# Moving the skip term of a state-space loop from VectorE to ScalarE, and two units of the last step past each other

## The chip, the cores and the metric

The kernel runs on one core of a Trainium2 chip. The metric is the device time of one execution in microseconds (us). The core has five engines with a program of their own each: TensorE (PE in the profile, its weight loads PEld), VectorE (DVE), ScalarE (ACT), GpSimd (POOL) and SyncE (SP, which issues DMAs). They meet only through semaphores: an engine waits until a semaphore has reached a value, and what stands behind the wait in its program waits too.

## The reference, cut to what matters

Three blocks are added to a residual stream of 1024 tokens by 512 channels: cross-attention, a state-space layer, a mixture of experts. The change lies in the state-space layer:

```python
xz = x @ W_in;  xe, z = split(xz)                  # 1024 channels each
xc = silu(causal_conv4(xe))
dt_raw, Bm, Cm = split(xc @ W_xproj)
dt = softplus(dt_raw @ W_dt + b_dt)
state = state * dec_t + (dt_t * x_t) * B_t         # one step after another
y_t = einsum('bhdn,bn->bhd', state, C_t)
y = y + xh * D_skip                                # the skip term
y = y * silu(z)
y = layernorm(y) * ln_g + ln_b
return y @ W_out
```

## The kernel before, in words

All arithmetic is in f32. The 1024 tokens are 8 tiles of 128 tokens (two sequences of 64 each); the 1024 inner channels lie as 8 groups (`MC`) of 128 partitions, so that a full tile of the layer is 128 partitions by 1024 elements. The state recurrence is cut into chunks of 8 tokens (`Q = 8`). Inside a chunk, the contribution of a token to the one j places later is formed for the distances j = 0 to 7 (`inside_chunks`). Distance 0 writes `y` as a product of `v` and a weight; each later distance forms the moved `v` ("moved"), the product into `tmp`, and adds `tmp` to `y` ("summed"). Each instruction of this sequence waits for the one before it through the semaphore `s_chain`. After distance 7, `skip` adds the term `xc * D_skip` to `y` in 8 instructions, one for each group of channels.

Every engine runs a `step(t)` for t = 0 to 7, written out by hand in program order. In step t the engines finish tile t and prepare tiles t+1 and t+2:

- **TensorE, step t:** transposes of the next input, `left_at_chunk_end(t)` (L1190), `chunk_updates(t)` (L1211), two of four groups of the input projection of tile t+2 (L1100), a unit of the shared expert at place 1 (down product L1291, up product L1309), `states_transposed(t)` (L1224), a unit at place 2, `from_states(t)` (L1234), `pairs(t+1)` (L1174) with the unit at place 3, `mean(t)` (L1246), `projection_x(t+2)`, a unit at place 4, `output(t)` (L1255), the variance (L1266), the unit at place 5, the other projections, the transposed input of the expert block (L1273), the router (L1280). The units exist only in steps 2 to 7; step 4 and step 7 have six, the others five.
- **ScalarE, step t:** copies out of PSUM for those products: L1467 and L1473, L1396 with four activations of L1401 each for the projections, the unit's Silu (L1461), the copies of the transposed states (L1482, four of them, for which `from_states` waits through `s_sT`), then the decays (L1445), the pair weights (L1451, for which distance 0 waits) and further activations.
- **VectorE, step t:** distances 6 and 7 of tile t, `skip(t)` (L1676), `offset_added` (L1696), softplus, `states` (L1687, L1689, which wait for the copies L1473), running sums, the convolution (L1609), `gated` (L1700 to L1702, waits for `from_states`), distance 0 of tile t+1 (L1656), the unit's product at place 3 (L1746), distance 1 (L1664, L1671, L1672), `centred` (L1721, for which `output` waits), distances 2 to 5 with variance, output (L1731) and the expert block's input (L1593) between them, then distances 6 and 7 where the next step is the last, and the unit's product at place 5.
- **GpSimd, step t:** products of the decays, the pairs, the two inverse roots.

Tile 0 has its distances and its skip term ahead of the loop. The last step has no tile to prepare. The expert block follows behind a barrier of all engines.

```python
                    chain(t, nc.vector.tensor_tensor(four(y[q], 0), four(v[0], 0), weight(0), ALU.mult))
```

is the whole arithmetic of distance 0 before.

Of the kernel before, what the change touches and what calls it, by code (L numbers as in the profile page):

```python
# [20 lines left out]
ALU = mybir.AluOpType  # L21
ACT = mybir.ActivationFunctionType
AX = mybir.AxisListType

P = 128
# [5 lines left out]
NT = N // P  # L31
# [6 lines left out]
MC = C // P  # L38
NS = 16
Q = 8  # L40
# [725 lines left out]
def state_space(nc, d, c, sb, sem, ps, xres, w_in_a, s_w_in, xf_d, xfp, logits, s_xf_d, s_zero_d, load_ahead, a):  # L766
# [105 lines left out]
    s_c0 = sem("B_conv_first")  # L872
    s_conv = sem("B_conv")
    s_xc = sem("B_xc")
    s_pr_mm = sem("B_pr_mm")
    s_pr = sem("B_pr")
    s_bt_mm = sem("B_bt_mm")
# [29 lines left out]
    s_sT = sem("B_sT")  # L907
    s_y2 = sem("B_y2")
    s_y = sem("B_y")
    s_ysum = sem("B_ysum")  # L910
    s_mean = sem("B_mean")
    s_yc = sem("B_yc")
    s_sq = sem("B_sq")
    s_sqsum = sem("B_sqsum")
    s_vcol = sem("B_vcol")
    s_out = sem("B_out")
    s_xf = sem("B_xf")
# [72 lines left out]

    N_W = 16 * 4

    OWN_F, OWN_C, OWN_B = 2 * MC + 3, 2 * Q - 1 + MC, 2 * (Q - 2) + 3

    def gpsimd(pool):
        def cleared():
# [79 lines left out]
    def tensor(pe):  # L1076
# [161 lines left out]
        def mean(t, q):  # L1238

            pe.wait_ge(s_y, t + 1)  # L1240
            of = y[q]
            if t in SUMMED:
                pe.wait_ge(s_ysum, 2 * SUMMED.index(t) + 2)
                of = ysum
            for m in range(of.shape[1]):
                mm = nc.tensor.matmul(ps[:, B_OUT, 0:P], c["ones_over_c"][:], of[:, m, :], start=(m == 0),  # L1246
                                      stop=(m == of.shape[1] - 1))
            mm.then_inc(s_mean, 1)

        def output(t, q):  # L1250

            pe.wait_ge(s_gain, MC)
            pe.wait_ge(s_yc, t + 1)
            for m in range(MC):
                mm = nc.tensor.matmul(ps[:, B_OUT, :], y[q][:, m, :], w_out[:, m, :], start=(m == 0), stop=(m == MC - 1))  # L1255
            mm.then_inc(s_out, 1)
            if t + 2 < NT:

                pe.wait_ge(s_pr, 6 * t + 18)
            pe.wait_ge(s_sq, t + 1)  # L1260
            of = sq
            if t in SUMMED:
                pe.wait_ge(s_sqsum, 2 * SUMMED.index(t) + 2)
                of = sqsum
            for m in range(of.shape[1]):
                mm = nc.tensor.matmul(ps[:, B_VAR, 0:1], of[:, m, :], c["ones_over_c"][:, 0:1], start=(m == 0),  # L1266
                                      stop=(m == of.shape[1] - 1))
            mm.then_inc(s_vcol, 1)
# [96 lines left out]
    def scalar(act):  # L1365
# [24 lines left out]
        def projections_in(t, q, parts):  # L1390
            for j in parts:
# [11 lines left out]
                else:  # L1403
                    nc.scalar.activation(zs[q][:, 4 * j - 8:4 * j - 4, :].rearrange("p m t -> p (m t)"), src,
                                         ACT.Silu).then_inc(s_xz, 1)

        def convolved(t, q):
            act.wait_ge(s_conv, MC * t + MC)
            nc.scalar.activation(xc[q][:], xc[q][:], ACT.Silu).then_inc(s_xc, 1)
# [43 lines left out]
        def shared(t, place):  # L1453
            n = unit.get((t, place))
            if n is None:
                return
            act.wait_ge(s_up, n + 1)
            if n > 1:

                act.wait_ge(s_dn, n - 1)  # L1460
            nc.scalar.activation(hT[n % 2][:], ps[:, B_UP, 0:PT], ACT.Silu).then_inc(s_sl, 1)  # L1461
# [14 lines left out]
        def states_transposed(t):  # L1476
            if t == 0:

                act.wait_ge(a.s_done, NT)
            for j in range(4):  # L1480
                act.wait_ge(s_sT_mm, 4 * t + j + 1)
                nc.scalar.copy(stT[:, j // 2, (j % 2) * 512:(j % 2 + 1) * 512], ps[:, B_ST[j], :]).then_inc(s_sT, 1)  # L1482
# [19 lines left out]
        def step(t, q, more, more2):  # L1502
            if more2:
                input_transposed(t + 2)
            if not more:
                shared(t, 0)
            left_at_chunk_end(t)
            if more:
                shared(t, 0)
            chunk_updates(t)  # L1510
            if more2:
                act.wait_ge(s_chain, OWN_C * (t + 1))
                projections_in(t + 2, q, [0, 1])
            shared(t, 1)
            states_transposed(t)
            shared(t, 2)
            if more2 and t >= 2:
                convolved(t + 2, q)
            if more:
                decays(t + 1)  # L1520
                pair_weights(t + 1)
            if more2 and t < 2:
                convolved(t + 2, q)
            shared(t, 3)
            if more2:
                projection_x(t + 2)
            if t < 2:
                squares(t, q)
            if more2:
                magnitudes(t + 2)  # L1530
            if t >= 2:
                squares(t, q)
            shared(t, 4)
            if more2:
                softplus(t + 2)
            shared(t, 5)
            if more2:
                projections_in(t + 2, q, [2])
            ffn_input_transposed(t)
            if more2:  # L1540
                projections_in(t + 2, q, [3])
            router(t)
# [6 lines left out]
    def vector(dve):  # L1549
# [15 lines left out]
        def chain(t, *instructions):  # L1565
            for ins in instructions:
                ins.then_inc(s_chain, 1)
            done["chain"] += len(instructions)
            dve.wait_ge(s_chain, OWN_C * t + done["chain"])

        def back(t, *instructions):
            for ins in instructions:
# [69 lines left out]
        def inside_chunks(t, q, distances, parts=("moved", "summed")):  # L1642
            def weight(j):

                return cbw[:, j, :].rearrange("p (k t) -> p k t", t=Q).unsqueeze(1)[:, :, :, j:Q].to_broadcast(
                    [P, MC, NK, Q - j])

            def four(t, j):
                return t[:].rearrange("p m (k t) -> p m k t", t=Q)[:, :, :, j:Q]

            for j in distances:
                if j == 0:
                    done["chain"] = 0
                    dve.wait_ge(s_v, 8 * t + 1)
                    dve.wait_ge(s_cbw, t + 1)
                    chain(t, nc.vector.tensor_tensor(four(y[q], 0), four(v[0], 0), weight(0), ALU.mult))  # L1656
                    dve.wait_ge(s_dec, 8 * t + 8)
                    continue
                if "moved" in parts:
                    new, old = v[j % 2], v[(j - 1) % 2]  # L1660
                    if j >= 2:

                        dve.wait_ge(s_vend, 8 * t + j - 1)
                    nc.vector.tensor_tensor(chunks(new)[:, :, j:Q], chunks(dec)[:, :, j:Q],  # L1664
                                            chunks(old)[:, :, j - 1:Q - 1], ALU.mult).then_inc(s_v, 1)
                if "summed" in parts:
                    dve.wait_ge(s_v, 8 * t + j + 1)
                    if t == 0:

                        dve.wait_ge(a.s_f1_mm, NT)  # L1670
                    chain(t, nc.vector.tensor_tensor(four(tmp, j), four(v[j % 2], j), weight(j), ALU.mult))  # L1671
                    chain(t, nc.vector.tensor_tensor(chunks(y[q])[:, :, j:Q], chunks(y[q])[:, :, j:Q],  # L1672
                                                     chunks(tmp)[:, :, j:Q], ALU.add))
# [24 lines left out]
        def gated(t, q):  # L1698
            dve.wait_ge(s_y2, t + 1)
            back(t, nc.vector.tensor_tensor(flat(v[1]), flat(prod[q]), banks(0, 2), ALU.mult))  # L1700
            back(t, nc.vector.tensor_tensor(y[q][:], y[q][:], v[1][:], ALU.add))
            nc.vector.tensor_tensor(y[q][:], y[q][:], zs[q][:], ALU.mult).then_inc(s_y, 1)  # L1702
            if t in SUMMED:
                dve.wait_ge(s_y, t + 1)
                groups_summed(t, st[:, 0:4, 0:P], y[q], s_ysum)

        def groups_summed(t, room, of, s_sum):
            n = 2 * SUMMED.index(t)
            nc.vector.tensor_tensor(room, of[:, 0:4, :], of[:, 4:8, :], ALU.add).then_inc(s_sum, 1)
            dve.wait_ge(s_sum, n + 1)  # L1710
            nc.vector.tensor_tensor(room[:, 0:2, :], room[:, 0:2, :], room[:, 2:4, :], ALU.add).then_inc(s_sum, 1)

        def squares_summed(t):
            if t in SUMMED:
                dve.wait_ge(s_sq, t + 1)
                groups_summed(t, st[:, 4:8, 0:P], sq, s_sqsum)

        def centred(t, q):
            dve.wait_ge(s_mean, t + 1)
# [16 lines left out]
        def ffn_input(t):  # L1736
            if t > 0:
                dve.wait_ge(s_xf_d, 16 * t)
            normalise(2, xf, t, s_xf)
# [36 lines left out]
        def step(t, q, more, more2):  # L1776
            if 0 < t < NT - 1:
                inside_chunks(t, q, range(FIRST_PAIRS + 1, Q))
            if t > 0:
                skip(t, q)  # L1780
            offset_added(t)
            if more:
                softplus(t + 1)
# [32 lines left out]
            if more:  # L1816
                inside_chunks(t + 1, 1 - q, [FIRST_PAIRS], ["summed"])
            ffn_input(t)
            if more and not more2:
                inside_chunks(t + 1, 1 - q, range(FIRST_PAIRS + 1, Q))  # L1820
            shared(t, 5)

        def last():
            shared_added(1)
# [877 lines left out]
```

## The time and the profile before

| what | us |
|---|---|
| median of 3 runs (1494.54 to 1495.18) | 1494.71 |
| the profiled execution's own time | 1496.75 |
| its span, from the first to the last instruction | 1495.0 |
| its state-space loop, from step 0's offset on VectorE to the expert block's first product | 383.4 to 879.05 |

The profiled execution took 2.04 us more than the median. Times in the rows below are us from the start of its span. A row of the timeline gives start, duration, engine, line and operation, names and shapes, the count of instructions merged into the row and, in brackets, the time for which the engine sat idle before it and what ended the wait. A row of the stretches gives, for each engine, the busy time and the count of instructions, and then the clock granted to TensorE as a share of full speed (1.00 is 2.4 GHz, 0.50 is 1.2 GHz).

### The profile page before, as it was taken

How to read it: one execution, taken by the hardware profiler on the slowest of the kernel's cores; microseconds unless marked ns; L12 is line 12 of the kernel's file. 1: busy time of each engine (PE TensorE's matmuls, PEld its weight loads, DVE VectorE, ACT ScalarE, POOL GpSimd, SP SyncE). 2: the span in 40 equal slices, each digit the busy share in tenths (PEclk: the TensorE clock that was granted, in tenths of full speed). 3: DMA queues.
4: the chain of work that ended last, by engine and by line, in shares of the span. 5: the costliest groups of instructions: out<-in, count | busy, mean ns of one | idle time of the engine just before them, and what ended most of it. 6: DMA issues, size and time to landing. Idle time of an engine off the chain costs nothing. (4 is left out here: it accounts for less than half of the span.)

```text
span 1495.0 us, 20871 instructions
## 1 busy us (share of the span) xinstructions
PE 1422.0 (95%) x8112; PEld 1063.7 (71%) x8112; DVE 707.9 (47%) x1470; ACT 385.8 (26%) x812; POOL 266.9 (18%) x379
## 2 busy tenths in 40 slices
PE   8899999998798999999989989999999999999998
PEld 4556665676677878777776768567868878778776
DVE  0245544549988887678767336511112121121124
ACT  1111221265545544444531210001111111111110
POOL 2011111214244151313324002310000000000003
PEclk9999999999697999999999999999999999999999
DMA  9733327400100122221232349655577577686734
GB/s 368 270 143 113 113 113 279 158 1 1 43 8 1 43 71 64 71 65 50 86 121 77 92 176 339 220 205 214 216 269 288 194 291 258 225 290 229 257 124 161
DMA packets 129888, 235.73 MB, mean 158 GB/s; under 512 B 8203, under 2 KB 40971, under 8 KB 125206
## 3 DMA queue, kind: packets, MB, share of 16 engines
q1 hardware_dynamic: 121846, 214.21, 40.0%
q0 software_dynamic: 4864, 15.21, 2.9%
q10 hardware_dynamic: 3104, 5.31, 1.0%
q8 instruction: 48, 0.79, 0.2%
q14 instruction: 26, 0.21, 0.0%
HBM read 217.34 MB, written 18.94 MB: 158 GB/s over the span
## 5 line engine op out<-in xcount | busy, mean ns | idle before, releaser
L2346 PEld LDWEIGHTS psC<-C_hTs,C_w 128*128 128x128 f32 x1536 | 209.3, 190 | 6.7 <-issue 6.7
L2346 PE MATMUL psC<-C_hTs,C_w 128*128 128x160 f32 x1536 | 212.1, 300 | 0.0
L2552 DVE TENSOR_TENSOR C_hTs<-C_sl,psC 128x160 f32<-128x160 f32 x128 | 41.1, 321 | 209.8 <-ACT C_sl L2422 209.8
L2354 PE MATMUL psC<-C_w,C_hTs 128*128 128x512 f32 x256 | 114.1, 598 | 0.9 <-DVE C_hTs L2552 0.8
L1100 PE MATMUL psAB<-arena,w_in_a 128*128 128x128 f32 x768 | 109.1, 279 | 1.4 <-ACT arena L1473 1.2
L2422 ACT ACTIVATE C_sl<-psC 128x160 f32<-128x160 f32 x128 | 38.9, 304 | 266.0 <-PE psC L2346 193.9
L2275 POOL DMA_INDIRECT C_gathered<-expert_rows,C_slot_i x16 | 16.7, 1046 | 478.6 <-DMA expert_rows<-C_gathered 474.0
L1100 PEld LDWEIGHTS psAB<-arena,w_in_a 128*128 128x128 f32 x768 | 97.7, 194 | 4.8 <-ACT arena L1473 2.2
L341 PEld LDWEIGHTS psAB<-arena 128*128 128x128 f32 x768 | 88.1, 192 | 14.0 <-issue 7.1
L341 PE MATMUL psAB<-arena 128*128 128x128 f32 x768 | 92.6, 278 | 2.1 <-ACT arena L522 1.4
L2354 PEld LDWEIGHTS psC<-C_w,C_hTs 128*128 128x128 f32 x256 | 47.3, 190 | 55.6 <-issue 54.6
L2557 DVE COPY C_gathered<-psC 32x512 f32<-32x512 f32 x16 | 10.9, 679 | 145.9 <-PE psC L2361 145.9
L2346 PEld LDWEIGHTS psC<-C_hTs,w_in_a 128*128 128x128 f32 x512 | 69.8, 190 | 6.8 <-issue 5.9
L2346 PE MATMUL psC<-C_hTs,w_in_a 128*128 128x160 f32 x512 | 71.7, 301 | 0.8 <-ACT C_hTs L2414 0.8
L1291 PE MATMUL psAB<-arena 128*128 128x512 f32 x128 | 65.3, 635 | 4.8 <-DVE arena L1746 2.7
L1046 POOL TENSOR_TENSOR arena<-arena,ones 128x128 f32<-128x128 f32 x64 | 58.3, 911 | 54.5 <-DVE arena L1664 54.5
L522 ACT COPY arena<-psAB 128x512 f32<-128x512 f32 x56 | 31.6, 588 | 123.6 <-PE psAB L334 81.6
L1309 PE MATMUL psAB<-xfp,arena 128*128 128x256 f32 x256 | 60.1, 384 | 0.0
L1309 PE MATMUL psAB<-arena 128*128 128x256 f32 x256 | 59.5, 384 | 0.0
L1309 PEld LDWEIGHTS psAB<-arena 128*128 128x128 f32 x256 | 48.7, 192 | 13.3 <-issue 6.8
L1255 PE MATMUL psAB<-arena 128*128 128x512 f32 x128 | 56.4, 593 | 1.7 <-DVE arena L1721 1.7
L1043 POOL TENSOR_TENSOR arena<-arena 128x128 f32<-128x128 f32 x56 | 57.1, 1019 | 0.0
(283 smaller groups left out, 2351.7 us busy)
## 6 DMA issues: line engine op xcount, KB each, us to landing
C_w<-in_ew SPq DMA_DIRECT2D x48, 1024.0 KB, 9.4
C_w<-in_ew SPq DMA_DIRECT2D x16, 2048.0 KB, 10.8
arena<-in_sw SPq DMA_DIRECT2D x96, 256.0 KB, 3.4
arena<-in_ctxT SPq DMA_DIRECT2D x16, 1024.0 KB, 7.0
arena<-in_ctx SPq DMA_DIRECT2D x16, 1024.0 KB, 7.0
w_in_a<-in_ew SPq DMA_DIRECT2D x16, 1024.0 KB, 7.2
C_w<-in_sw SPq DMA_DIRECT2D x8, 1024.0 KB, 15.8
C_w<-in_sw SPq DMA_DIRECT2D x3, 2048.0 KB, 13.2
```

The lines of the kernel that those rows point to most:

```text
L341: mm = nc.tensor.matmul(ps[:, bank, m * P:(m + 1) * P], w[:, k, m * P:(m + 1) * P], src[:, k, :], start=(k == 0), stop=(k == KD - 1))
L522: nc.scalar.copy(flat(dst), ps[:, bank, :]).then_inc(s_out, 1)
L1043: nc.gpsimd.tensor_tensor(pch[:, :, j:j + 1], pch[:, :, j - 1:j], dch[:, :, j:j + 1], ALU.mult).then_inc(s_prod, 1)
L1046: nc.gpsimd.tensor_tensor(vend[:].rearrange("p m (k t) -> p (m k) t", t=Q)[:, :, Q - 1 - j:Q - j], v[j % 2][:].rearrange("p m (k t) -> p ( ...
L1100: mm = nc.tensor.matmul(ps[:, banks[j], a * P:(a + 1) * P], w_in[k][:, m * P:(m + 1) * P], xmT[:, k, :], start=(k == 0), stop=(k == KD - 1))
L1255: mm = nc.tensor.matmul(ps[:, B_OUT, :], y[q][:, m, :], w_out[:, m, :], start=(m == 0), stop=(m == MC - 1))
L1291: mm = nc.tensor.matmul(ps[:, B_DOWN + i, :], hT[n % 2][:, i * P:(i + 1) * P], w2r[n % 2][:], start=(n % UN == 0), stop=(n % UN == UN - 1))
L1309: mm = nc.tensor.matmul(ps[:, B_UP, a * PT:(a + 1) * PT], w13r[n % 2][:, a, k, :], xfp[n // UN][:, k, :], start=(k == 0), stop=(k == KD - 1))
L2346: mm = nc.tensor.matmul(ps[:, 2 + m % 3, a * CAP:(a + 1) * CAP], w_of(q, a, k, m), xsT[q][:, k, :], start=(k == 0), stop=(k == KD - 1))
L2354: mm = nc.tensor.matmul(ps[:, 5 + q, :], eT[q][:, m, 0:P], w2[q][:, m, :], start=(m == 0), stop=(m == MH - 1))
L2422: nc.scalar.activation(sl[m % 2][:, 0:CAP], ps[:, 2 + m % 3, 0:CAP], ACT.Silu).then_inc(s_esl, 1)
L2552: nc.vector.tensor_tensor(eT[q][:, m, :], sl[m % 2][:, 0:CAP], ps[:, 2 + m % 3, CAP:2 * CAP], ALU.mult).then_inc(s_e, 1)
```

## The change

Four things change.

1. For tiles 1 to 7 `skip` on VectorE is gone (tile 0 keeps it). In step t, ScalarE forms the term of tile t+1 in a new function `skips`, 8 activations `Identity` of 128x128 with a scale per partition that write `y`. It stands between the unit's Silu at place 1 and the copies of the transposed states.
2. Distance 0 of tiles 1 to 7 writes its product to `tmp`, waits for `s_skip`, and adds `tmp` to `y` in one more VectorE instruction over 128x1024.
3. In step 6 VectorE's product of the unit at place 5 stands ahead of distances 6 and 7 of tile 7 and no longer behind them.
4. The counts of `s_chain` follow, and two semaphores of the group sums become one (`s_sum`), with the same waits.

```diff
+        def skips(t, q):
+            act.wait_ge(s_xc, t + 1)
+            if t == 1:
+
+                act.wait_ge(a.s_z3, NT)
+            else:
+
+                act.wait_ge(s_out, t - 1)
+            for m in range(MC):
+                nc.scalar.activation(y[q][:, m, :], xc[q][:, m, :], ACT.Identity,
+                                     scale=chan[:, m, 6:7]).then_inc(s_skip, 1)
...
             if more2:
-                act.wait_ge(s_chain, OWN_C * (t + 1))
+                act.wait_ge(s_chain, chains(t + 1))
                 projections_in(t + 2, q, [0, 1])
             shared(t, 1)
+            if more:
+                skips(t + 1, 1 - q)
             states_transposed(t)
...
-                    chain(t, nc.vector.tensor_tensor(four(y[q], 0), four(v[0], 0), weight(0), ALU.mult))
+                    if t == 0:
+                        chain(t, nc.vector.tensor_tensor(four(y[q], 0), four(v[0], 0), weight(0), ALU.mult))
+                    else:
+                        chain(t, nc.vector.tensor_tensor(four(tmp, 0), four(v[0], 0), weight(0), ALU.mult))
+                        dve.wait_ge(s_skip, MC * t)
+                        chain(t, nc.vector.tensor_tensor(y[q][:], y[q][:], tmp[:], ALU.add))
                     dve.wait_ge(s_dec, 8 * t + 8)
...
-            if t > 0:
-                skip(t, q)
+            done["chain"] = 0
             offset_added(t)
...
             ffn_input(t)
+            shared(t, 5)
             if more and not more2:
                 inside_chunks(t + 1, 1 - q, range(FIRST_PAIRS + 1, Q))
-            shared(t, 5)
```

## Rows read from the trace of the kernel before

**Rows 1.** The page, busy time and share of the span by engine.

```profile
PE 1422.0 (95%) x8112; PEld 1063.7 (71%) x8112; DVE 707.9 (47%) x1470; ACT 385.8 (26%) x812; POOL 266.9 (18%) x379
```

**Rows 2.** The chain that ended last in order of time, its start.

```profile
879.05 8.83 PE psC L2310 x32
```

**Rows 3.** Stretches, steps 0 and 3: busy PE, PEld, DVE, ACT, POOL, then PEclk.

```profile
383.40:436.00 52.60, 45.95 (x318) 40.03 (x316) 49.56 (x87) 26.30 (x49) 23.09 (x29) 0.85 0.13 36
...
554.36:620.70 66.34, 64.40 (x410) 51.12 (x409) 52.69 (x95) 30.84 (x57) 20.40 (x27) 1.00 0.21 64
```

**Rows 4.** Timeline of step 0, ScalarE, TensorE and VectorE.

```profile
394.99 2.07 ACT L1482 COPY arena<-psAB 128x512 f32<-128x512 f32 x4
...
397.11 5.57 PE L1234 MATMUL psAB<-B_cd,arena 128*128 128x64 f32 x32 [1.52 <-ACT arena L1482]
...
403.40 1.22 DVE L1700 TENSOR_TENSOR arena<-arena,psAB 128x1024 f32<-128x1024 f32 x1
...
414.78 7.10 PE L1255 MATMUL psAB<-arena 128*128 128x512 f32 x16 [0.53 <-DVE arena L1721]
```

**Rows 5.** Timeline of step 1, VectorE and TensorE.

```profile
442.30 0.43 DVE L1687 TENSOR_TENSOR arena<-arena 128x256 f32<-128x256 f32 x1 [1.95 <-ACT arena L1473]
...
452.72 6.47 PE L1234 MATMUL psAB<-B_cd,arena 128*128 128x64 f32 x32 [2.28 <-ACT arena L1482]
...
459.23 1.22 DVE L1700 TENSOR_TENSOR arena<-arena,psAB 128x1024 f32<-128x1024 f32 x1 [1.54 <-PE psAB L1234]
...
470.61 7.11 PE L1255 MATMUL psAB<-arena 128*128 128x512 f32 x16 [1.13 <-DVE arena L1721]
```

**Rows 6.** Timeline, four instructions that give prices.

```profile
352.83 2.45 ACT L1375 ACTIVATE arena<-ones,arena 128x128 f32<-128x128 f32 x8 [2.84 <-PE psAB L442]
...
551.55 2.78 DVE L1676 SCALAR_TENSOR_TENSOR arena<-arena 128x128 f32<-128x128 f32 x8
...
585.01 1.23 DVE L1701 TENSOR_TENSOR arena<-arena 128x1024 f32<-128x1024 f32 x1
...
787.51 1.55 DVE L1702 TENSOR_TENSOR arena<-arena 128x1024 f32<-128x1024 f32 x1
```

**Rows 7.** Stretches at the lower clock, columns as in rows 3.

```profile
398.80:402.70 3.90, 3.90 (x21) 3.78 (x20) 3.83 (x15) 0.58 (x3) 0.00 (x0) 0.50 0.00 0
...
453.40:459.20 5.80, 5.80 (x30) 5.68 (x29) 4.25 (x16) 3.01 (x9) 0.00 (x0) 0.50 0.00 1
...
815.20:822.10 6.90, 5.21 (x10) 2.88 (x11) 4.77 (x13) 0.17 (x1) 1.05 (x2) 0.51 0.31 100
```

**Rows 8.** Timeline of step 3, VectorE, ScalarE and TensorE.

```profile
561.71 0.42 DVE L1687 TENSOR_TENSOR arena<-arena 128x256 f32<-128x256 f32 x1 [3.00 <-ACT arena L1473]
...
573.75 2.06 ACT L1482 COPY arena<-psAB 128x512 f32<-128x512 f32 x4
...
580.04 3.68 PE L1234 MATMUL psAB<-B_cd,arena 128*128 128x64 f32 x32
...
591.81 0.42 DVE L1746 TENSOR_TENSOR arena<-arena,psAB 128x256 f32<-128x256 f32 x1 [0.50 <-ACT arena L1461]
...
593.70 1.98 PE L1291 MATMUL psAB<-arena 128*128 128x512 f32 x4
...
600.65 7.03 PE L1255 MATMUL psAB<-arena 128*128 128x512 f32 x16
```

**Rows 9.** Timeline of step 6 into step 7, VectorE, TensorE and ScalarE.

```profile
792.85 0.42 DVE L1746 TENSOR_TENSOR arena<-arena,psAB 128x256 f32<-128x256 f32 x1 [0.50 <-ACT arena L1461]
...
793.51 1.88 PE L1291 MATMUL psAB<-arena 128*128 128x512 f32 x4
...
815.72 0.17 ACT L1500 COPY logits<-psAB 128x16 f32<-128x16 f32 x1 [1.30 <-PE psAB L1280]
...
816.85 0.42 DVE L1746 TENSOR_TENSOR arena<-arena,psAB 128x256 f32<-128x256 f32 x1
...
817.37 3.75 PE L1291 MATMUL psAB<-arena 128*128 128x512 f32 x4 [1.69 <-issue]
```

More of the change, by code:

```diff
@@ L874, in state_space @@
     s_xc = sem("B_xc")
+    s_skip = sem("B_skip")
     s_pr_mm = sem("B_pr_mm")
@@ L909, in state_space @@
     s_y = sem("B_y")
-    s_ysum = sem("B_ysum")
     s_mean = sem("B_mean")
@@ L913, in state_space @@
     s_sq = sem("B_sq")
-    s_sqsum = sem("B_sqsum")
+    s_sum = sem("B_group_sum")
     s_vcol = sem("B_vcol")
@@ L991, in state_space, with chains @@
     N_W = 16 * 4
-    OWN_F, OWN_C, OWN_B = 2 * MC + 3, 2 * Q - 1 + MC, 2 * (Q - 2) + 3
+    OWN_F, OWN_B = 2 * MC + 3, 2 * (Q - 2) + 3
+    def chains(t):
+        return 2 * Q * t + (MC - 1 if t > 0 else 0)
     def gpsimd(pool):
@@ L1242, in mean @@
             if t in SUMMED:
-                pe.wait_ge(s_ysum, 2 * SUMMED.index(t) + 2)
+                pe.wait_ge(s_sum, 4 * SUMMED.index(t) + 2)
                 of = ysum
@@ L1262, in output @@
             if t in SUMMED:
-                pe.wait_ge(s_sqsum, 2 * SUMMED.index(t) + 2)
+                pe.wait_ge(s_sum, 4 * SUMMED.index(t) + 4)
                 of = sqsum
@@ L1568, in chain @@
             done["chain"] += len(instructions)
-            dve.wait_ge(s_chain, OWN_C * t + done["chain"])
+            dve.wait_ge(s_chain, chains(t) + done["chain"])
         def back(t, *instructions):
@@ L1704, in gated, with groups_summed @@
                 dve.wait_ge(s_y, t + 1)
-                groups_summed(t, st[:, 0:4, 0:P], y[q], s_ysum)
-        def groups_summed(t, room, of, s_sum):
-            n = 2 * SUMMED.index(t)
+                groups_summed(4 * SUMMED.index(t), st[:, 0:4, 0:P], y[q])
+        def groups_summed(n, room, of):
             nc.vector.tensor_tensor(room, of[:, 0:4, :], of[:, 4:8, :], ALU.add).then_inc(s_sum, 1)
@@ L1715, in squares_summed @@
                 dve.wait_ge(s_sq, t + 1)
-                groups_summed(t, st[:, 4:8, 0:P], sq, s_sqsum)
+                groups_summed(4 * SUMMED.index(t) + 2, st[:, 4:8, 0:P], sq)
         def centred(t, q):
```

## The prediction

> **What bounds the kernel now.** I read the page first: TensorE is busy for 95% of the span, though part of that is waiting at a lower clock [rows 1]. The chain that ended last begins at 879.05, behind the barrier after the loop [rows 2], so the 616 us after it can only be moved as a block: whatever the change does must show in the end of the loop. The stretches by step come next, since the loop has two kinds of steps. In step 3, TensorE is busy for 64.4 of 66.3 us and at full clock; VectorE is busy for 52.7. In step 0, where the units of the shared expert are missing, it is the other way round: VectorE 49.6 of 52.6, TensorE 46.0, and the mean clock is 0.85 [rows 3]. So a term of VectorE or ScalarE can cost or give time in steps 0 and 1, and at the seam of step 6 and step 7; in steps 2 to 5 it must first eat a cover. The timelines then show who releases whom, step by step.
>
> **Prices.** Eight `Identity` activations of 128x128 with a scale per partition exist already: 2.45 us from the first start to the last end. Consecutive activations overlap by about 0.1 us, so I take 2.35 for what stands behind them, bounds 2.3 and 2.45. The removed skip took 2.78 us on VectorE. The added addition reads two tensors of 128x1024 in the scratch memory and writes one, as L1701 does: 1.23, with the gap 1.25; the longest row of that shape is 1.55 [rows 6]. VectorE thus has 1.53 us less per tile, but 1.25 more early in a step and 2.78 less late in it. Where these sit matters, not their sum. The Trainium skill ("ScalarE: Activation LUTs", Rules for kernel authors) sends a multiplication to VectorE rather than ScalarE; the rows disagree for this form, 2.45 against 2.78, so nothing in the sum hangs on it.
>
> **Step 0.** ScalarE's copies L1482 start at 394.99 straight behind the projections' activations, with no idle mark, and TensorE's `from_states` (L1234) starts at 397.11 after 1.52 us of idling for exactly these copies [rows 4]. The eight activations are put in front of the copies, with nothing to hide them: L1234 starts at 397.11 + 2.35 = 399.46. The clock had fallen to 0.50 at 398.80, in the middle of it: 1.69 us ran at full clock, the other 3.88 at half [rows 4, 7]. At full clock the whole takes 3.68 [rows 8], so 1.99 us' worth took 3.88, a factor 1.95; started behind the fall it takes 3.68 x 1.95 = 7.2 and ends at 406.6. `gated` on VectorE (L1700) started at 403.40 with no idle, so it slips by 3.2; were the duration still 5.57, by 1.7. I take 3.2, since the fall stands in the trace ahead of the new start and more idling does not speak for a later fall. Then distance 0 has its addition, 1.25, and `output` on TensorE (L1255) had idled 0.53 for `centred`, which lies behind it [rows 4]: all of it passes on. Behind L1255 TensorE leads to the end of the step, and VectorE's saved 2.78 comes after that; it only lengthens the 1.95 us for which `states(1)` already waits on L1473 [rows 5]. Sum 4.45, bounds 2.95 and 4.95 (addition at 1.55 plus gap, activations at 2.45).
>
> **Step 1.** The same two places. L1234 had idled 2.28 for the copies; VectorE had idled 1.54 for L1234 and TensorE 1.13 for `centred` [rows 5]. Here even the 2.35 passes whole. L1234 took 6.47, of it 5.80 at half clock [rows 5, 7]; wholly at half it takes 7.1 to 7.2, another 0.7. With the addition 2.35 + 0.7 + 1.25 = 4.3, bounds 3.6 and 4.7.
>
> The Trainium skill ("TensorE: Matmul & The Clock Gate", What's actually happening) says that the throttled clock is the default and that activity releases it. The rows show such falls behind sparse stretches, and by that rule the longer idling makes no start of L1234 faster; by it the sum of the two steps is the same 8.75 that the rows give, and it alone speaks against the low ends 2.95 and 3.6.
>
> **Steps 2 to 5.** I cost both parts at nothing, and name the covers with step 3's rows. The activations now push L1482 from 573.75 to 576.1, its end to 578.2; L1234 starts at 580.04, behind the unit at place 2, a cover of 1.9 us. The addition delays the unit's product (L1746) at place 3 by 1.25 - 0.50 = 0.75, to an end at 593.0; the down product (L1291) that needs it starts at 593.70, a cover of 0.7. `centred` slips by the same 0.75 and would end at 598.7, and `output` starts at 600.65 [rows 8]. If a cover were gone, each would cost its excess, at most 0.5 per step. Nor is there a gain: `states` waits 3.00 us for L1473 directly after where the skip was [rows 8]; the saved 2.78 makes that 5.8. The wait for `s_skip` is free: the activations end some 13 us before distance 0.
>
> **Step 6 and its seam with step 7.** `skips(7)` is again under the unit at place 2. But the unit's product at place 3 would end at 794.04 rather than 793.27, and L1291 started at 793.51 with no other wait: loss 0.6 [rows 9]. After that, waits for the variance swallow the rest of the addition. At the seam, TensorE is ready at 815.9, behind the copy of the logits (815.72 + 0.17), but L1291 starts only at 817.37, when the product at place 5, which stood behind distances 6 and 7 and ended at 817.27, is done. Moved ahead of them it ends near 814.2: gain 1.42 [rows 9]. The clock was at half from 815.2 to 822.1; of this TensorE worked from 817.37 on, 4.7 us, and half of that, 2.35, was lost to the clock [rows 7, 9]. Whether 0.27 us of idling in place of 1.69 keeps the clock up, no row shows; bounds 0 and 2.35, taken half-way, 1.2. Distances 6 and 7 end about 1.2 us later than before, which the unit at step 7's place 0 covers. Sum -(1.42 + 1.2 - 0.6) = -2.0, bounds -0.8 and -3.2. Step 7 itself has only waits for TensorE and ScalarE and moves as a block.
>
> **The sum.** 4.45 + 4.3 - 2.0 = 6.75. The span goes from 1495.0 to 1501.75, the profiled execution's time from 1496.75 to 1503.5; that execution stood 2.04 above the median, so the median goes to 1494.71 + 6.75 = 1501.5. All ends together: 2.95 + 3.6 - 3.2 = 3.35 and 4.95 + 4.7 - 0.8 = 8.85, that is 1498.1 to 1503.6.
>
> **The rivals.** First, faster: VectorE paces every step, and each tile is 1.53 us shorter: 7 x 1.53 = 10.7, to 1484.0. VectorE's share in step 0 speaks for it [rows 3], the waits of `states` for L1473 (1.95 in step 1, 3.00 in step 3) against it. It decides only where that wait is under 1.53 us and the addition's 1.25 is not on the way to `output`. Second, no change: ScalarE's eight activations are covered in steps 0 and 1 after all (they would run while TensorE still transposes the states, and L1234 would start as before), and only the additions cost: 2 x 1.25 - 2.0 = 0.5, to 1495.2. Against it: the copies carry no idle mark ahead of them [rows 4], so there is no room. Third, slower still: the wait ahead of L1255 grows and the clock falls under it too; the 7.1 us [rows 4, 5] would become about twice that. Once: 1501.5 + 7 = 1508.5. For it speaks that each step already has a fall behind a sparse stretch; against it, L1255 ran at full clock after waits of 0.53 and 1.13, and new waits there grow by less than the addition's length.
>
> **How the numbers follow.** About 0.2%, 3.0 us, is what a measurement of this kernel can tell from no change. Forecast 0.74 (slower; a twentieth of it falls under 3.0 us), no change 0.12, slower still 0.08, faster 0.06. So slower 0.78, within 0.2% 0.15, faster 0.07 with a small share for a seam that gives all and steps that lose less. The likeliest time is 1501.5. The forecast's own range holds 0.74; downwards it is taken to the second rival at 1495.2, and the top stays at the bounds' 1503.6, rounded to 1504: together some 0.82.
>
> **What the profile after would show.** Eight activations of about 0.39 us each directly ahead of L1482's successor in every step; `from_states` in steps 0 and 1 starting 2.3 us later against the projections and lasting near 7.1 at 0.50; `output` there waiting for `centred` still; step 0 near 57.0 and step 1 near 60.1 long where they were 52.6 and 55.8; steps 3 to 5 within 0.3 us of before, with the wait ahead of `states` near 5.8; TensorE's wait at the seam near 0.3 instead of 1.69. Wrong I would be by a cover of 0.7 us that breaks in steps 2 to 5, by `from_states` not being what `gated` waits for in step 0, or by the clock: if it rises earlier in steps 0 and 1, the loss falls by up to 2 us.

## The result, and the profile after

The changed kernel takes 1508.03 us (median of 4 runs, 1507.10 to 1508.09), the kernel before 1494.95 beside it (1494.54 to 1495.92): a ratio of 1.0085, 95% interval 1.0068 to 1.0103. It is slower by 13.1 us where 6.75 were predicted. The profiled executions, 1508.06 and 1496.75, lie 11.3 apart; that is the sum which the rows below have to give.

The page after, its busy times by engine, and the first link of the chain behind the barrier:

```profile
PE 1427.8 (95%) x8112; PEld 1067.5 (71%) x8112; DVE 702.8 (47%) x1421; ACT 401.6 (27%) x868; POOL 285.8 (19%) x379
```

```profile
890.38 8.83 PE psC L2332 x32
```

VectorE lost 5.1 us of work [rows 1] and the kernel still became slower. The expert block starts at 890.38, 11.33 later [rows 2]: all of the difference lies in the loop, and the block moved as a whole.

The stretches of steps 0, 1 and 3 and then of the two places in steps 0 and 1 where the clock matters (columns as in rows 3; the granted clock is the third figure from the end):

```profile
383.70:439.96 56.26, 47.35 (x304) 40.93 (x303) 48.02 (x80) 27.13 (x54) 22.30 (x26) 0.80 0.11 34
439.96:503.46 63.50, 53.65 (x330) 45.83 (x330) 48.59 (x80) 31.56 (x61) 24.59 (x28) 0.76 0.01 5
566.39:632.70 66.31, 64.37 (x410) 51.09 (x409) 52.21 (x88) 33.03 (x65) 23.56 (x28) 1.00 0.19 60
399.40:406.90 7.50, 7.03 (x33) 6.91 (x33) 4.33 (x16) 2.75 (x9) 0.00 (x0) 0.50 0.00 0
...
419.90:423.20 3.30, 3.24 (x4) 1.52 (x5) 3.20 (x4) 1.00 (x1) 2.44 (x2) 0.50 0.00 0
...
481.70:488.10 6.40, 6.06 (x7) 2.52 (x8) 6.19 (x8) 1.06 (x1) 4.49 (x4) 0.50 0.01 3
```

Step 3 is 66.31 long, as before (66.34) [rows 3]. These stretches end at VectorE's next offset, which the missing skip brings about 2.8 us forward; so step 0 is only 3.66 longer, and the delay on TensorE is read from the timelines. The mean clock of step 0 fell from 0.85 to 0.80. The first of the short stretches is `from_states`, which lay partly at half clock before [rows 7] and now lies there wholly. The other two are new: half clock under `output`.

The timeline of step 0, ScalarE, TensorE and VectorE in turn:

```profile
395.44 2.45 ACT L1421 ACTIVATE arena<-arena 128x128 f32<-128x128 f32 x8
397.78 2.04 ACT L1499 COPY arena<-psAB 128x512 f32<-128x512 f32 x4
...
399.87 7.09 PE L1239 MATMUL psAB<-B_cd,arena 128*128 128x64 f32 x32 [4.00 <-ACT arena L1499]
...
407.00 1.22 DVE L1724 TENSOR_TENSOR arena<-arena,psAB 128x1024 f32<-128x1024 f32 x1 [3.23 <-PE psAB L1239]
...
413.01 1.22 DVE L1680 TENSOR_TENSOR arena<-arena 128x1024 f32<-128x1024 f32 x1
...
418.61 1.21 DVE L1744 TENSOR_TENSOR arena<-arena,psAB 128x1024 f32<-128x1024 f32 x1
...
419.96 8.78 PE L1260 MATMUL psAB<-arena 128*128 128x512 f32 x16 [1.89 <-DVE arena L1744]
```

and of step 1, VectorE and TensorE:

```profile
449.08 0.42 DVE L1711 TENSOR_TENSOR arena<-arena 128x256 f32<-128x256 f32 x1 [4.20 <-ACT arena L1490]
...
461.58 7.09 PE L1239 MATMUL psAB<-B_cd,arena 128*128 128x64 f32 x32 [4.59 <-ACT arena L1499]
...
468.70 1.22 DVE L1724 TENSOR_TENSOR arena<-arena,psAB 128x1024 f32<-128x1024 f32 x1 [4.22 <-PE psAB L1239]
...
482.04 10.16 PE L1260 MATMUL psAB<-arena 128*128 128x512 f32 x16 [2.40 <-DVE arena L1744]
```

Read against rows 4 and 5, step 0 adds up so: `gated` (L1724) starts 3.60 later, of it 0.30 that the loop already began later; `output` (L1260) starts 5.18 later, so 1.58 came between the two, where the addition (L1680) stands; and `output` takes 8.78 instead of 7.10, another 1.68. Its end is 6.86 later. Step 1: `from_states` 8.86 later, which is 2.00 more than those 6.86; 0.62 for its duration (7.09 for 6.47); 1.95 between `gated` and `output`; 3.05 for `output` itself (10.16 for 7.11). Its end is 14.48 later.

Step 3 (VectorE's wait ahead of `states`, ScalarE, TensorE), 14.48 later than before in its `from_states` [rows 8]:

```profile
576.20 0.43 DVE L1711 TENSOR_TENSOR arena<-arena 128x256 f32<-128x256 f32 x1 [4.88 <-ACT arena L1490]
...
588.08 2.43 ACT L1421 ACTIVATE arena<-arena 128x128 f32<-128x128 f32 x8
590.42 2.01 ACT L1499 COPY arena<-psAB 128x512 f32<-128x512 f32 x4
...
594.52 3.68 PE L1239 MATMUL psAB<-B_cd,arena 128*128 128x64 f32 x32
...
607.24 0.42 DVE L1769 TENSOR_TENSOR arena<-arena,psAB 128x256 f32<-128x256 f32 x1
608.18 1.98 PE L1296 MATMUL psAB<-arena 128*128 128x512 f32 x4
```

From step 1's end to step 6 nothing is added: 14.48 in step 3, 14.47 in step 6 (795.56 for 781.09, shown next). The copies end at 592.43, 2.1 ahead of `from_states`; the unit's product at place 3 ends at 607.66, 0.5 ahead of the down product. The covers held.

TensorE in step 6 before, its `from_states`, and then in the changed kernel the same, place 3 and the seam:

```profile
781.09 3.68 PE L1234 MATMUL psAB<-B_cd,arena 128*128 128x64 f32 x32
```

```profile
795.56 3.68 PE L1239 MATMUL psAB<-B_cd,arena 128*128 128x64 f32 x32
...
808.60 1.98 PE L1296 MATMUL psAB<-arena 128*128 128x512 f32 x4 [0.45 <-DVE arena L1769]
...
830.99 1.98 PE L1296 MATMUL psAB<-arena 128*128 128x512 f32 x4 [0.26 <-ACT logits L1517]
```

Place 3 comes 15.09 later than in rows 9, so 0.62 was lost there. At the seam the wait is 0.26 instead of 1.69, and the down product takes 1.98 instead of 3.75: the clock does not fall. `from_states` of step 7 is 11.33 later (853.38 for 842.05), so step 6 and the seam gave back 14.47 - 11.33 = 3.14. 6.86 + 7.62 - 3.14 = 11.34.

### The profile page after: what moved, and what is told of

Its sections match the earlier page's. It is cut to its first block and busy times, and to the rows that moved or that the text cites. A ratio compares the mean times of both kernels' runs of the same rounds, so it can differ in the third digit from the quotient of the medians.

```text
span 1506.3 us, 20891 instructions
## 1 busy us (share of the span) xinstructions
PE 1427.8 (95%) x8112; PEld 1067.5 (71%) x8112; DVE 702.8 (47%) x1421; ACT 401.6 (27%) x868; POOL 285.8 (19%) x379
## 5 line engine op out<-in xcount | busy, mean ns | idle before, releaser
L1051 POOL TENSOR_TENSOR arena<-arena,ones 128x128 f32<-128x128 f32 x64 | 62.4, 974 | 54.8 <-DVE arena L1688 54.8
L1260 PE MATMUL psAB<-arena 128*128 128x512 f32 x128 | 61.1, 634 | 4.3 <-DVE arena L1744 4.3
L1314 PE MATMUL psAB<-xfp,arena 128*128 128x256 f32 x256 | 60.1, 384 | 0.0
```

Source lines behind the costliest of these rows:

```text
L1051: nc.gpsimd.tensor_tensor(vend[:].rearrange("p m (k t) -> p (m k) t", t=Q)[:, :, Q - 1 - j:Q - j], v[j % 2][:].rearrange("p m (k t) -> p ( ...
L1314: mm = nc.tensor.matmul(ps[:, B_UP, a * PT:(a + 1) * PT], w13r[n % 2][:, a, k, :], xfp[n // UN][:, k, :], start=(k == 0), stop=(k == KD - 1))
```

## The experiments

Twelve kernels ran on the chip. Each median stands beside runs of the kernel before on the same chip (1494.90, 1495.30 and 1495.26 for the three groups of four). The last column is taken from the profiled execution: the start of step 3's `from_states` less the 580.04 of before [rows 8]. It holds what steps 0 to 2 cost, without the seam; for the changed kernel it is +14.48. The first kernel changes nothing ahead of that point and reads +0.44, the sixth nothing in steps 0 and 1 and reads +0.72, which is about the column's uncertainty. Part of that is the start of the loop, VectorE's first offset, which lies between 383.1 and 384.2 in these traces (383.40 before), and at 385.00 in e7's: 1.60 of e7's 3.47 is there before the loop begins.

| run | median us (range) | ratio to before [95%] | step 3 |
|---|---|---|---|
| e1_seam | 1492.08 (1490.92 to 1494.85) | 0.9983 [0.9974, 0.9993] | +0.44 |
| e2_acts_only | 1501.39 (1499.47 to 1504.41) | 1.0048 [1.0031, 1.0065] | +5.03 |
| e3_acts_behind | 1501.07 (1498.13 to 1502.16) | 1.0033 [1.0020, 1.0045] | +7.37 |
| e4_warm_output | 1504.38 (1503.26 to 1505.68) | 1.0064 [1.0048, 1.0081] | +12.26 |
| e5_centred_first | 1504.75 (1504.28 to 1505.64) | 1.0062 [1.0045, 1.0079] | +11.05 |
| e6_tiles_3_to_7 | 1492.74 (1491.73 to 1494.18) | 0.9981 [0.9971, 0.9990] | +0.72 |
| e7_reordered | 1493.57 (1492.24 to 1495.19) | 0.9987 [0.9978, 0.9997] | +3.47 |
| e8_seam_warm | 1492.91 (1488.76 to 1493.42) | 0.9977 [0.9967, 0.9986] | -0.21 |
| e9_half_fill | 1488.48 (1487.42 to 1495.51) | 0.9961 [0.9947, 0.9976] | -2.78 |
| e10_two_fill | 1501.68 (1500.39 to 1502.21) | 1.0040 [1.0025, 1.0054] | +10.30 |
| e11_order_only | 1493.00 (1489.81 to 1496.72) | 0.9987 [0.9976, 0.9998] | +1.36 |
| e12_both_mended | 1497.02 (1496.62 to 1500.94) | 1.0021 [1.0011, 1.0032] | +3.12 |

### One part alone

**e1_seam**, the kernel before with the third part of the change and no other:

```diff
             ffn_input(t)
+            shared(t, 5)
             if more and not more2:
                 inside_chunks(t + 1, 1 - q, range(FIRST_PAIRS + 1, Q))
-            shared(t, 5)
```

> The kernel before with one part of the change alone: VectorE's product of the unit at place 5 ahead of distances 6 and 7 in step 6. Theory (the change loses in steps 0 and 1 and wins at the seam of steps 6 and 7): faster by 1.4 us, the wait that goes, and by up to 2.3 more where the clock holds; 1491.2 to 1493.5, and the unit's down product at the seam lasts 1.98 in place of 3.75. Rival (the profiled gain at the seam came from the skip that VectorE no longer does in step 6 and 7, not from the move): no change, 1495.

Measured: 2.8 us less by the medians. In its trace step 6's `from_states` to step 7's takes 57.11 (before 60.96, the changed kernel 57.82). The move gives 3.85, near the 3.7 that its theory gave at most; the changed kernel gains 0.71 less, of it the 0.62 at place 3.

**e2_acts_only**, the kernel before with ScalarE's activations at the place of the change; VectorE keeps distance 0 and the skip term, so that the activations' results are overwritten and cost only their time:

```diff
             shared(t, 1)
+            if more:
+                skips(t + 1, 1 - q)
             states_transposed(t)
```

> The kernel before with the eight activations added on ScalarE at the place of the change, in all steps; VectorE keeps its skip, waits for the activations, and overwrites what they wrote, so the output is the same. Theory: the activations alone delay the product from the states in steps 0 and 1 by 2.4 each and put it wholly at the lower clock, 3.2 + 3.0 on the path: 1501; with the clock falling under the output product as well (1.7 + 3.05) up to 1506. Rival (the addition on VectorE is what costs, the activations are covered): under 1 us, 1495 to 1496.

Measured: 6.5 us more by the medians, 5.03 in the trace. TensorE in steps 0 and 1:

```profile
399.43 7.09 PE L1234 MATMUL psAB<-B_cd,arena 128*128 128x64 f32 x32 [4.09 <-ACT arena L1494]
...
417.94 7.11 PE L1255 MATMUL psAB<-arena 128*128 128x512 f32 x16 [0.83 <-DVE arena L1736]
...
475.64 7.10 PE L1255 MATMUL psAB<-arena 128*128 128x512 f32 x16 [0.68 <-DVE arena L1736]
```

`output` is 3.16 later in step 0 and 5.03 in step 1, and no clock falls under it: 7.11 and 7.10. This part of the change behaves as predicted in step 0; in step 1 it adds 1.87 where the prediction's terms give 3.05.

**e3_acts_behind**, the changed kernel with the activations moved behind the copies, so that only the additions are left in the way:

```diff
-            if more:
-                skips(t + 1, 1 - q)
             states_transposed(t)
+            if more:
+                skips(t + 1, 1 - q)
```

> The changed kernel with the eight activations behind the four copies of the transposed states on ScalarE, in all steps, so that the copies wait for nothing new. Theory: what is left is the addition, 1.6 + 2.0 in steps 0 and 1, less 3.1 at the seam: 1495.5; the output products last 7.1. Rival (the addition makes the longer wait that lets the clock fall under the output product): 1.7 + 3.05 more, 1500.

Measured: 6.2 more by the medians although the seam is in it, 7.37 in the trace. TensorE in steps 0 and 1:

```profile
397.27 6.16 PE L1239 MATMUL psAB<-B_cd,arena 128*128 128x64 f32 x32 [1.75 <-ACT arena L1499]
...
416.43 9.98 PE L1260 MATMUL psAB<-arena 128*128 128x512 f32 x16 [2.38 <-DVE arena L1744]
...
476.45 8.80 PE L1260 MATMUL psAB<-arena 128*128 128x512 f32 x16 [3.55 <-DVE arena L1744]
```

The theory's 1495.5 failed and the rival's 1500 held: the additions alone make a wait of 2.38 and 3.55 us ahead of `output`, and `output` takes 2.9 and 1.7 us more. So it is the additions that bring the new fall, not the activations.

### The clock under `output`

**e4_warm_output** and **e10_two_fill** are the changed kernel with four, or two, products into a bank that nothing reads at that time, ahead of the wait of `output`:

```diff
+            if t < 2:
+                pe.wait_ge(s_gain, MC)
+                for m in range(4):        # e10: range(2)
+                    nc.tensor.matmul(ps[:, 5, :], c["ones_over_c"][:], w_out[:, m % MC, :], start=True, stop=True)
             output(t, q)
```

> The changed kernel with four products of 128x512 on TensorE ahead of its wait for the centred tile, in steps 0 and 1, into a bank that nothing reads in these steps: they only fill the idle 1.9 and 2.4 us. Theory (the clock falls under the output product because of the sparse stretch ahead of it): the output products last 7.1 in place of 8.8 and 10.2, the kernel gets faster than the changed one by 4 to 4.8 us, 1503.3. Rival (the lower clock there is set by the stretch further back, the product from the states): no change, 1508.

> The changed kernel with two filling products of 128x512 (1.8 us, by four in 3.6 us) instead of four ahead of output's wait in steps 0 and 1. Theory (the clock falls under output because TensorE stands still for 1.9 and 2.4 us ahead of it): output takes 7.1 us in both steps without being delayed, some 4.7 us less than the changed kernel, about 1503.3, and one less than with four. Rival (two do not hold the clock): output at 8.8 and 10.2 us as in the changed kernel, about 1508.

Measured: with four, `output` takes 7.03 in both steps and the median falls by 3.65; with two it falls by 6.35. TensorE in e10, steps 0 and 1:

```profile
418.51 1.98 PE L1353 MATMUL psAB<-arena,ones_over_c 128*128 128x512 f32 x4
420.41 7.10 PE L1260 MATMUL psAB<-arena 128*128 128x512 f32 x16
...
477.18 1.98 PE L1353 MATMUL psAB<-arena,ones_over_c 128*128 128x512 f32 x4
480.06 7.11 PE L1260 MATMUL psAB<-arena 128*128 128x512 f32 x16 [0.90 <-DVE arena L1748]
```

Two products (four rows, 1.98 us) fit into the wait and hold the clock; four (3.6 us) were longer than the wait and delayed `output` themselves. In the trace e10 gains 4.18 (10.30 for 14.48), of the 4.73 that the two slow `output`s cost. Another 1.7 us of the two traces' difference lies in step 4, where a fall of the clock comes and goes between executions (the last section has it); the last 0.5 of the medians' 6.35 stays open. The Trainium skill ("TensorE: Matmul & The Clock Gate", What's actually happening) says that the throttled clock is the default and activity releases it; these rows agree, 10.16 us against 7.11 with nothing changed ahead but 1.98 us of filling products.

**e5_centred_first** leaves the additions and takes distance 1 out of the way in steps 0 and 1:

```diff
+            if t < 2:
+                centred(t, q)
             if more:
                 inside_chunks(t + 1, 1 - q, [1])
             if t + 3 < NT:
                 input_normed(t + 3)
-            centred(t, q)
+            if t >= 2:
+                centred(t, q)
```

> The changed kernel with one reordering on VectorE in steps 0 and 1: the centring of tile t ahead of distance 1 of tile t+1 (it was behind it), so that the addition no longer stands between the mean and the output product by way of distance 1. Theory (the addition costs through the wait for the centring, and through the clock that falls during it): the output products start without a wait and last 7.1 in both steps; 4 to 5 us faster than the changed kernel, 1503.5, and the rest of VectorE's sequence then sets the end of these steps. Rival (VectorE's total length sets the end of steps 0 and 1, wherever the centring stands): 1507 to 1508.

Measured: 3.3 less than the changed kernel. `output` starts without a wait, at 418.28 and 476.77, and takes 7.13. But what was put behind comes late: TensorE's transposes of the block's input (L1278), which had waited 0.90 in step 0 of the changed kernel, wait now for VectorE in steps 0 and 1:

```profile
434.99 0.66 PE L1278 MATMUL psAB<-ident,arena 128*128 128x128 f32 x4 [3.04 <-DVE arena L1612]
...
493.85 0.66 PE L1278 MATMUL psAB<-ident,arena 128*128 128x128 f32 x4 [3.41 <-DVE arena L1612]
```

By step 2's `from_states` e5's trace is 4.67 ahead of the changed kernel's. It has 3.43 left in step 3, because its clock is at half from 566.9 to 570.3, a fall in step 2 that no other trace here has. So e5's profiled time says 1.2 us too little for the move; whether its other runs have that fall, no trace shows.

**e12_both_mended** puts e3 and e5 together: activations behind the copies, centring ahead of distance 1.

> The changed kernel with the activations behind the four copies of the states AND, in steps 0 and 1, the centring ahead of distance 1. Theory (two causes, each mended by its own move): what remains is VectorE's addition of 1.25 us in each step, less 2.8 us at the seam, 1494 to 1496. Rival (one of the moves does not add to the other, as VectorE stays late for the next step's block input): 1499 or more.

Measured: 1497.02, 1.0 above the theory's bracket and 2.0 below the rival's. In the trace steps 0 to 2 cost 3.12 instead of 14.48. TensorE in step 1, and a stretch behind it:

```profile
469.58 7.13 PE L1260 MATMUL psAB<-arena 128*128 128x512 f32 x16
...
487.16 0.82 PE L1278 MATMUL psAB<-ident,arena 128*128 128x128 f32 x4 [3.91 <-DVE arena L1612]
```

```profile
487.50:490.90 3.40, 3.40 (x18) 3.40 (x17) 3.20 (x6) 1.01 (x2) 3.07 (x5) 0.50 0.20 77
```

Both delays ahead of `output` are gone: it starts 0.62 and 1.03 earlier than in the kernel before (414.16 and 469.58) and takes 7.13. Each can be taken away by order alone. What is left is not one addition per step, though it is near their 2.5: `from_states` of step 1 is 0.17 later than before (452.89), and the rest comes behind `output` in step 1, where the transposes L1278 wait 3.91 us for VectorE (485.72 without a wait before) and the clock is at half behind that wait. In step 0 the same transposes are 1.67 later, but the half clock that the kernel before has from 436.4 to 439.8 does not come (1.00 there), and most of the delay is made up. How much of the 3.12 is VectorE's addition and how much the clock, no run separates.

### Where the skip term costs nothing

**e6_tiles_3_to_7** gives tiles 1 and 2 back to VectorE, so that only steps 2 to 6 have activations and additions:

```diff
-            if more:
+            if more and t >= 2:
                 skips(t + 1, 1 - q)
...
-                    if t == 0:
+                    if t < 3:
                         chain(t, nc.vector.tensor_tensor(four(y[q], 0), four(v[0], 0), weight(0), ALU.mult))
```

> The changed kernel with the activations and the addition for tiles 3 to 7 alone; tiles 1 and 2 keep VectorE's skip as before. Theory (all of the loss arises in steps 0 and 1, the other steps hide both): what is left is the seam, 1492.1 as with the seam alone, 0.6 more where the addition delays the unit of step 6. Rival (steps 2 to 5 lose a part too): above 1494.

Measured: 1492.74, the theory's 1492.1 and up to 0.6 more (e1 alone: 1492.08). Steps 2 to 6 hide both parts but for place 3, and gain nothing by them.

### A version that beats both

Four kernels start from the kernel before with e1's move. **e8_seam_warm** puts filling products into TensorE's waits in steps 0 and 1 (four ahead of `from_states`, three ahead of the pairs, five ahead of the mean). **e7_reordered** adds a new order on VectorE in the same steps. **e11_order_only** has that order without products, **e9_half_fill** the order and five products in place of the twelve (two, one and two):

```diff
+        def warm(n):
+            pe.wait_ge(s_gain, MC)
+            for m in range(n):
+                nc.tensor.matmul(ps[:, 6, :], c["ones_over_c"][:], w_out[:, m, :], start=True, stop=True)
...
+            if t < 2:                      # not in e8
+                centred(t, q)
+                inside_chunks(t + 1, 1 - q, [1])
+                input_normed(t + 3)
+                inside_chunks(t + 1, 1 - q, [2, 3])
+                variance(t)
+                inside_chunks(t + 1, 1 - q, [4], ["moved"])
+                output(t)
...
```

> As the run with the new order, but VectorE's order as before: the seam and the twelve filling products alone. Theory: the product from the states and the mean run at full clock, but in step 0 VectorE's sequence hides that; 1.5 us less in step 1: 1490.5. Rival (the products only take TensorE's time, the clock stays low in these sparse stretches): 1492 or slower.

> The kernel before with the seam moved, with twelve products of 128x512 on TensorE in each of steps 0 and 1 that only fill its waits around the product from the states and ahead of the mean, and in these steps with VectorE's sequence in another order: the centring ahead of distance 1, the variance ahead of distance 4, the output inside it. Theory (steps 0 and 1 are paced by TensorE's lower clock and by VectorE's distances between mean and output): mean 1.95 in place of 3.78, output without a wait, 3 us less in step 0 and 4 in step 1 beside the seam: 1485. Rival (VectorE's total sets these steps): 1490 to 1492.

> The kernel before with the move of the unit's product and VectorE's new order in steps 0 and 1, with no filling product. Theory (the half clock of from_states is what remains): from_states keeps its mixed clock and the order alone gives at most 1 to 2 us beyond the move alone, 1490 to 1492. Rival (the order itself was what the waits needed): under 1489.

> The kernel before with the move of the unit's product, VectorE's new order in steps 0 and 1 and half of the filling products of the run with all of them (two ahead of from_states, one ahead of the pairs, two ahead of the mean, into a bank that nothing reads). Theory (the clock of TensorE is what steps 0 and 1 lose, and the full set of fillers was only too long): the fillers now fit into the waits, the mean starts up to 3.6 us earlier in each step than with all of them, about 1487 to 1488 us. Rival (VectorE's total work sets the length of steps 0 and 1): about 1492, as with the move of the unit's product alone.

Measured: e8 and e7 held the clock (`from_states` 3.68, mean 1.95) and gained nothing beyond e1, since the products were longer than the waits and delayed the mean (410.83 and 412.42 in step 0, 407.19 before). So e7 missed its theory of 1485 and its rival of 1490 to 1492, and e8 came out at its rival's time but not for its reason, that the clock stays low; two of e8's ten runs were at 1488.8. The order alone, e11, gives 1493.00, no more than e1 either and 1.0 above its theory's bracket. Five products with the order give 1488.48, as the theory had it, 6.8 below the kernel before and 4.5 below e11. Step 0 of e9, TensorE:

```profile
396.11 1.88 PE L1316 MATMUL psAB<-arena,ones_over_c 128*128 128x512 f32 x4
398.12 3.79 PE L1234 MATMUL psAB<-B_cd,arena 128*128 128x64 f32 x32
...
407.87 2.05 PE L1246 MATMUL psAB<-arena,ones_over_c 128*128 128x128 f32 x16 [1.83 <-DVE arena L1713]
...
412.33 7.13 PE L1255 MATMUL psAB<-arena 128*128 128x512 f32 x16
```

`from_states` takes 3.79 at full clock, yet `gated` starts no earlier (404.08, before 403.40): VectorE's convolution ends only then. The gain in step 0 comes through the mean, 2.05 us against 3.79 in e11, and the products behind it: `output` starts at 412.33 for e11's 414.99. In step 1 the clock fell again under the mean, which took 3.21; so little was added there: `output` starts 3.69 ahead of e11's, and 3.12 of that was there at `from_states`. Two of e9's ten runs were at 1495.2 and 1495.5, so the version does not hold its gain in every execution.

## Why the prediction missed the size

**The addition, in steps 0 and 1: the step that failed.** The prediction let 1.25 us pass to `output` once in each step, and gave the clock behind that wait no term. Measured were 1.58 and 1.95 until `output` starts, and 1.68 and 3.05 more under it: 8.26 where 2.50 stood. The first part is the addition with distance 1 behind it, whose instructions also became slower, in step 1 from 1.09, 1.09 and 1.24 in the trace before to 1.24, 1.24 and 1.41. The second part is the third rival, to which 0.08 was given and which was priced once. It was turned down because "new waits there grow by less than the addition's length"; they grew from 0.53 to 1.89 and from 1.13 to 2.40, 1.36 and 1.27, the addition's length and a little more. e3 shows that the additions alone do this, e10 that keeping TensorE at work takes it away; in e2 `output` kept its full clock after waits of 0.83 and 0.68. The rival's price of 7 per fall was too high: `output` does not lie wholly at half clock.

**The activations: right in mechanism, and near in size.** Predicted for step 0 a slip of `gated` by 3.2, measured 3.30 beside the 0.30 of the loop's start; `from_states` at 7.2, measured 7.09, at 0.50. For step 1 2.35 + 0.7 was predicted, 2.00 + 0.62 measured. Alone (e2) they cost 5.03 in the trace against 6.25 by the prediction's terms, and 6.5 by the medians. e2 and e3 add up to 12.40; the change costs 14.48. These 2.1 us of the two together no run resolves.

**Steps 2 to 5 at nothing: right**, to 0.02 us from step 3 to step 6, and e6 confirms it. The wait ahead of `states` in step 3 grew to 4.88 and not to 5.8, which cost nothing either; 0.57 of the difference is VectorE's offset and softplus, which took 4.92 for 4.35 (the last section says beside what).

**The seam: right in mechanism, small in size.** Predicted -2.0 with bounds to -3.2, measured -3.14. The loss at place 3 is 0.62 for 0.6. The difference is the clock, taken half-way at 1.2 of 2.35: it did not fall at all in the profiled execution. It can: in e12's and e8's traces the same down product takes 3.15 and 3.38 instead of 1.98, behind the same wait of 0.26. So its full gain in the changed kernel's trace is in part luck.

**The other rivals.** VectorE has less work and no step is shorter by it (step 3: 66.31 and 66.34), so the first is out. Its price was too high as well: VectorE's work fell by 5.1 us and not by 10.7. The second needed the copies to start as before; they start at 397.78 for 394.99, straight behind the activations.

**The sum.** By terms 4.45 + 4.3 - 2.0 stands against 6.86 + 7.62 - 3.14. The range ended at 1504 because the addition's upper bound was the length of one instruction, and the clock of the product behind it had no term there. The lengths told for steps 0 and 1, 57.0 and 60.1, left out that the missing skip moves the end of the stretch; measured were 56.26 and 63.50.

**The prices.** The 2.45 of ScalarE against the 2.78 of VectorE do not compare like with like. VectorE's eight instructions also add to `y`, for which the change needs another 1.25 on VectorE; and their 2.78 was taken beside GpSimd's pair products. In the last step of the kernel before, which has no such products, the same eight take 2.19:

```profile
817.19 2.19 DVE L1676 SCALAR_TENSOR_TENSOR arena<-arena 128x128 f32<-128x128 f32 x8
```

So the rows do not show that ScalarE is the quicker engine for this term. The sum did not use the comparison.

**The medians.** They lie 13.1 apart, the profiled executions 11.3. The kernel before's own profiled execution was 1.8 above its median, the changed one's was at its median. The fall in step 4 that the last section shows is in both profiled executions and worth 1.7; that most other runs of the kernel before lack it would account for the rest, but only the profiled executions have a trace, so this is argued and not shown.

## What to carry to other kernels

Price an instruction added ahead of a wait of TensorE at its own length plus what the clock does to the product behind the wait: here 1.25 us of VectorE became 3.3 to 5.0 us per step. Ask first whether what TensorE waits for can go ahead of it, since order alone took 11.4 of the 14.5 us of steps 0 to 2 away (e12). A short wait that cannot be removed can be filled with products that nobody needs, but they should be shorter than the wait: two gave 6.35 by the medians where four, which outlasted it, gave 3.65. Moving work out of a busy engine paid nothing where that engine's wait simply grew.

## What the runs showed of the hardware beyond expectation

**One place, two clocks.** In step 4 the same sequence behind the same wait of 0.77 us ran at either clock. TensorE and then the stretch around it, in the profiled execution of the kernel before:

```profile
623.37 1.26 PE L1190 MATMUL psAB<-ident,arena 128*128 128x128 f32 x8 [0.77 <-ACT arena L1388]
624.42 3.42 PE L1291 MATMUL psAB<-arena 128*128 128x512 f32 x4
```

```profile
624.00:626.00 2.00, 2.00 (x6) 1.10 (x5) 1.10 (x1) 1.17 (x2) 0.00 (x0) 0.52 0.00 0
```

and in e1's, where no instruction ahead of it differs:

```profile
623.81 1.06 PE L1190 MATMUL psAB<-ident,arena 128*128 128x128 f32 x8 [0.77 <-ACT arena L1388]
624.71 1.88 PE L1291 MATMUL psAB<-arena 128*128 128x512 f32 x4
```

```profile
624.40:626.40 2.00, 2.00 (x9) 1.07 (x8) 1.14 (x1) 1.08 (x2) 0.00 (x0) 1.00 0.00 0
```

From step 3's `from_states` to step 4's it is 72.84 us with the fall and 71.15 without. Of the fourteen profiled executions seven had it (the kernel before, the changed one, e5, e6, e7, e8, e11). A profiled execution can so differ by 1.7 us from its neighbours without any edit.

**VectorE and GpSimd take longer beside each other.** GpSimd's four pair products ran beside VectorE's skip in the kernel before; beside its offset and softplus GpSimd then stood idle. With the skip gone they run beside offset and softplus. GpSimd and then one instruction of softplus on VectorE, in step 0 and the start of step 1 before:

```profile
432.84 1.92 POOL L1022 TENSOR_TENSOR arena<-arena 128x128 f32<-128x128 f32 x4
...
441.13 0.46 POOL L1026 TENSOR_TENSOR arena<-own_chunk,arena 128x128 f32<-128x128 f32 x1 [6.37 <-PE psAB L1211]
...
437.87 1.22 DVE L1629 TENSOR_TENSOR arena<-arena 128x1024 f32<-128x1024 f32 x1
```

and after:

```profile
439.63 4.17 POOL L1027 TENSOR_TENSOR arena<-arena 128x128 f32<-128x128 f32 x4
...
442.12 1.42 DVE L1648 TENSOR_TENSOR arena<-arena 128x1024 f32<-128x1024 f32 x1
```

The four products take 4.17 us for 1.92, and the three instructions of softplus 1.36, 1.42 and 1.31 for 1.22, 1.22 and 1.23. The same stands in step 3. In e12 three other products of GpSimd take 0.46, 0.47 and 0.64 us while VectorE waits 0.55 us and then reads PSUM; in the changed kernel the same three, beside VectorE's additions and products, take 1.08, 1.32 and 1.49. Over the loop this is part of why VectorE's work fell by less than its prices said. No run was made to separate it; it is read from these rows.
